# Rows of the last two strips placed by one-hots on chip, with more expert weights prepared between products

## The chip, the cores and the metric

The kernel runs on one core of a Trainium2 chip. TensorE (PE) multiplies matrices and has a sequence of weight loads of its own (PEld); VectorE (DVE), ScalarE (ACT) and GpSimd (POOL) work element by element; SyncE (SP) issues most transfers. Every engine works through its own list of instructions in order and waits on semaphores; transfers run on 16 DMA engines that all queues share. The metric is the device time of one execution in microseconds.

## The reference, cut to what matters

```python
N, C, E, F, K = 4096, 256, 8, 512, 2
A = adj + eye(N); d = rsqrt(A.sum(1))
x = x + elu(((A * d[:, None] * d[None, :]) @ layernorm(x)) @ w)
z = layernorm(x)
logits = z @ gate_w + gate_b
vals, idx = top_k(logits, 2); weights = softmax(vals)
x = x + sum over the 2 chosen experts e of weights[e] * (relu(z @ w1[e] + b1[e]) @ w2[e] + b2[e])
```

`w1` is 8 matrices of 256 x 512, `w2` 8 of 512 x 256. All is float32.

## The kernel before, in words

**Graph layer.** The 4096 rows are 8 strips of 512 (32 tiles of 128). The adjacency matrix is 64 blocks of 512 x 512, multiplied in the order of a table written by hand (`ORDER`, steps 0 to 63). A float32 product is made of three with the operands split into a high and a low part; ACT makes the high parts of a block (L740), DVE the low parts (L917, the "split"), PE the product (L1187), SP fetches blocks ahead into a ring. When all blocks of a strip are done, the strip (a "unit"; the last strip is two units of two tiles, `left` and `right`) is finished: exponential and relu on ACT (L763, L769), `x2` on DVE (L972, L974), row moments on DVE, normalising on ACT (L780, the result is `xh`), transposes on PE (L1221), copies on ACT (L790), gate logits on PE (L1234). `plan.script` lists all this by step, and every engine walks through the same list and takes what is its own.

**Routing.** Strips are grouped in six routes, `ROUTES = [(7, 6), (5, 4), (1,), (0,), (3,), (2,)]`. For a route DVE picks the two best experts of every row (`choose`, L1015 to L1032), PE counts the rows ahead of each in its expert (`ranks`, L1247 to L1252), DVE adds that up to a place (`order`, L1039 to L1053), and POOL sends each row's number and weight (a note of 8 bytes) to its place in DRAM, by an indirect transfer for each tile and choice (`send_notes`, L672): 64 in all, 8 each for the last four routes. An expert has a region of 4096 places. Once all notes have landed they are read back as pages of 128 (L712); `slots()` finds which pages hold rows and gives them to 71 slots (`owner`, L1062 to L1074), PE brings the notes into slot order with one-hot matmuls (L1293, L1297), and `tables()` writes the tables `ids`, `dst`, `gates`, `tile_expert` and `due` (L1081 to L1086). `tables()` is DVE's last call in this stage.

**Weights.** The 16 expert matrices (512 KB each; 0 to 7 in this list are `w1`, 8 to 15 `w2`) are fetched by SP to a staging place (L537, `fetch`), copied rounded by ACT (L808, the high part), and DVE subtracts (L1092, `low_part`). They lie where the graph layer's operands were, so most must wait for the products. `BETWEEN` names the steps of fetch, high and low part of the first ones; the others come after the products, `STAGED` names their staging places (4 pieces of `ring_end` and 2 of `sum_v`, which a later matrix takes over after the low part of the earlier), and `AFTER` says where DVE's low parts stand:

```python
STAGED = [0, 1, 2, 3, 4, 5, 0, 1, 2, 3, 4, 5, 0]
BETWEEN = [(41, 42, 43), (41, 43, 44), (45, 46, 47)]
AFTER = ((3, 4, 5), (6, 7), (8, 9, 10, 11, 12, 13, 14, 15))
```

Behind the last fetch SP loads the biases, repeated over all partitions (`b1a`, `b2a`, L634, L635). The stage ends when every engine is done and SP's loads are in.

**Experts.** 71 rounds, one for each slot of 128 rows: POOL gathers rows (L1417) and adds results to DRAM (L1431); PE transposes (L1527), multiplies by `w1` (L1516), transposes h (L1547), multiplies by `w2` (L1539); DVE adds the bias to h (L1476), makes low parts (`xgl` L1483, `hl` L1495) and adds the second bias (`plain`, L1490).

## Time and profile before

| what | value |
|---|---|
| median of three runs | 826.33 us |
| lowest, highest | 824.81, 830.72 us |
| the profiled execution | 827.79 us |
| its span in the trace | 825.8 us |
| mean granted PE clock | 0.935 |
| busy: PE, DVE, ACT, POOL | 87, 62, 47, 38% |

The profiled execution is one more execution; what lies around its span is 2.0 us. Rows of the trace are in microseconds from the start of the span. Busy shares are means over stages with different limits, so the stages are looked at apart.

### The profile page before, as it was taken

The page shows a single profiled execution, that of the slowest core. Times are in us where ns is not written, and L with a number is a line of the kernel's source. Part 1 is how long each engine was busy: PE and PEld are TensorE (multiplying, and loading weights), DVE is VectorE, ACT ScalarE, POOL GpSimd, SP SyncE. Part 2 cuts the span into 40 slices and gives each one's busy share as a digit, 9 for nine tenths or more (in the row PEclk, how much of TensorE's full clock was granted, in tenths as well). Part 3 has the DMA queues.
Part 4 walks back from the last instruction along what each step waited for, and adds up shares of the span by engine and source line. Part 5 has one row for each costly group of instructions (what it writes and reads, how often), then busy time and mean ns, then how long its engine had stood idle before and what let it go on. Part 6 is the DMA issues. An engine that isn't in the chain of part 4 may idle for free. (4 is left out here: it accounts for less than half of the span.)

```text
span 825.8 us, 16204 instructions
## 1 busy us (share of the span) xinstructions
PE 718.9 (87%) x5436; PEld 682.2 (83%) x5437; DVE 515.1 (62%) x1045; ACT 391.3 (47%) x549; POOL 317.8 (38%) x418
## 2 busy tenths in 40 slices
PE   4879789999999999999999940189999999999980
PEld 4869789999999999999999940178888888888870
DVE  3666766687785856777765777045656656656650
ACT  3767664646455555675556363023333333433430
POOL 3000000000000001223487878247777777777740
PEclk9899999999999999999999955589999999999995
DMA  9986888776667677566899679324444444444436
GB/s 334 403 359 260 331 327 315 291 264 241 262 221 274 229 278 296 180 231 243 290 148 210 124 200 245 94 58 71 71 72 69 76 69 71 76 65 75 76 43 212
DMA packets 55991, 160.12 MB, mean 194 GB/s; under 512 B 7360, under 2 KB 37184, under 8 KB 43328
## 3 DMA queue, kind: packets, MB, share of 16 engines
q1 hardware_dynamic: 38896, 136.89, 48.9%
q0 software_dynamic: 15904, 19.35, 14.6%
q10 hardware_dynamic: 1136, 3.15, 1.2%
q8 instruction: 35, 0.57, 0.3%
q14 instruction: 20, 0.16, 0.1%
HBM read 141.20 MB, written 22.35 MB: 198 GB/s over the span
## 5 line engine op out<-in xcount | busy, mean ns | idle before, releaser
L1187 PE MATMUL ps_prod<-w1r,w2r 128*128 128x256 f32 x1664 | 309.1, 286 | 10.4 <-DVE w2r L917 6.6
L1187 PEld LDWEIGHTS ps_prod<-w1r,w2r 128*128 128x128 f32 x1664 | 264.4, 194 | 11.1 <-DVE w2r L917 7.1
L1187 PE MATMUL ps_prod<-w1l,w2r 128*128 128x256 f32 x832 | 237.1, 285 | 0.0
L917 DVE TENSOR_TENSOR w2r<-raw,w2r 128x2048 fp32r<-128x2048 f32 x55 | 126.0, 2292 | 79.4 <-ACT w2r L740 79.1
L740 ACT ACTIVATE w2r<-raw 128x2048 fp32r<-128x2048 f32 x55 | 105.2, 1912 | 123.8 <-PE ps_prod L1187 101.0
L1187 PEld LDWEIGHTS ps_prod<-w1l,w2r 128*128 128x128 f32 x832 | 161.4, 194 | 0.0
L1431 POOL DMA_INDIRECT sums<-yo,dst x71 | 112.8, 1588 | 45.2 <-ACT yo L1460 41.2
L696 POOL MEMSET eb<- 128x256 f32 x1 | 0.3, 317 | 298.2 <-DVE w1l L942 298.2
L1455 ACT ACTIVATE hr<-ps_ht 128x512 fp32r<-128x512 f32 x71 | 42.7, 602 | 117.4 <-PE ps_ht L1547 117.4
L672 POOL DMA_INDIRECT notes<-note,place x64 | 82.5, 1288 | 24.1 <-issue 18.9
L1539 PE MATMUL ps_o<-w2r,hr 128*128 x284 | 85.6, 302 | 3.6 <-issue 2.0
L1417 POOL DMA_INDIRECT xg<-rows,ids x71 | 70.6, 994 | 30.7 <-issue 21.1
L1539 PE MATMUL ps_o<-w2l,hr 128*128 x284 | 80.2, 283 | 0.0
L1539 PE MATMUL ps_o<-w2r,hl 128*128 x284 | 80.1, 282 | 0.0
L1187 PE MATMUL ps_x<-w1r,w2r 128*128 128x256 f32 x384 | 72.1, 287 | 3.4 <-DVE w2r L917 3.4
L1495 DVE SCALAR_TENSOR_TENSOR hl<-ps_ht,hr 128x512 fp32r<-128x512 f32 x71 | 49.1, 692 | 38.8 <-ACT hr L1455 38.8
L1187 PEld LDWEIGHTS ps_x<-w1r,w2r 128*128 128x128 f32 x384 | 61.7, 196 | 3.6 <-DVE w2r L917 3.6
L1516 PE MATMUL ps_h<-w1r,xgr 128*128 x142 | 62.6, 441 | 2.1 <-DVE xgl L1483 1.0
L1490 DVE TENSOR_TENSOR plain<-ps_o,b2a 128x256 f32<-128x256 f32 x71 | 30.2, 426 | 53.2 <-PE ps_o L1539 53.2
L1539 PEld LDWEIGHTS ps_o<-w2r,hr 128*128 128x128 f32 x284 | 53.7, 189 | 11.4 <-issue 6.1
L1450 ACT ACTIVATE xgr<-ps_xt 128x256 fp32r<-128x256 f32 x71 | 27.4, 386 | 72.2 <-PE ps_xt L1527 72.2
L1476 DVE TENSOR_TENSOR h<-ps_h,b1a 128x512 f32<-128x512 f32 x71 | 49.1, 691 | 18.3 <-PE ps_h L1516 17.9
(183 smaller groups left out, 1310.6 us busy)
## 6 DMA issues: line engine op xcount, KB each, us to landing
raw<-adj_in SPq DMA_DIRECT2D x55, 1024.0 KB, 6.7
raw<-adj_rows_in SPq DMA_DIRECT2D x18, 1024.0 KB, 8.0
spare_l<-adj_rows_in SPq DMA_DIRECT2D x9, 1024.0 KB, 7.7
spare_r<-adj_rows_in SPq DMA_DIRECT2D x8, 1024.0 KB, 7.7
spare_r<-adj_in SPq DMA_DIRECT2D x5, 1024.0 KB, 6.6
ring_end<-w_in SPq DMA_DIRECT2D x9, 512.0 KB, 8.4
acc<-x_in SPq DMA_DIRECT2D x8, 512.0 KB, 12.3
spare_l<-adj_in SPq DMA_DIRECT2D x4, 1024.0 KB, 7.0
```

The costliest lines, as they stand in the source:

```text
L672: pool.indirect_dma_start(notes, bass.IndirectOffsetOnAxis(ap=to, axis=0), note[:, route.u % NOTES, k, n, :], None).then_inc(notes_sent[ro ...
L740: act.activation(ar[:, b.n % 2, :, :], ring(b.slot), ACT.Copy).then_inc(a_high, 1)
L917: dve.tensor_tensor(al[:, b.n % 2, :, :], ring(b.slot), ar[:, b.n % 2, :, :].bitcast(F32), ALU.subtract).then_inc(a_low, 1)
L1187: last = pe.matmul(halves[b.group.half][:, i, :], lhs, rhs, start=(b.first and sub == 0 and i % 2 == 0 and q == 0), stop=(b.closes and sub ...
L1417: pool.indirect_dma_start(xg[:, q % RG, :], None, rows, bass.IndirectOffsetOnAxis(ap=ids[:, q:q + 1].bitcast(U32), axis=0)).then_inc(xg_lo ...
L1431: pool.indirect_dma_start(sums, bass.IndirectOffsetOnAxis(ap=dst[:, q:q + 1].bitcast(U32), axis=0), yo[:, q % 2, :], None, compute_op=ALU. ...
L1455: act.activation(hr[:, k, :], ps_ht[:, k, :], ACT.Relu).then_inc(h_high, 1)
L1476: dve.tensor_tensor(h[:, :], ps_h[:, k, :], b1a[:, bass.ds(e, 1), :].rearrange("p e f -> p (e f)"), ALU.add).then_inc(h_ready, 1)
L1490: dve.tensor_tensor(plain[:, 1 - k, :], ps_o[:, 1 - k, 0:C], b2a[:, bass.ds(e, 1), :].rearrange("p e f -> p (e f)"), ALU.add).then_inc(o_r ...
L1495: dve.scalar_tensor_tensor(hl[:, k, :], ps_ht[:, k, :], 0.0, hr[:, k, :].bitcast(F32), ALU.max, ALU.subtract).then_inc(h_low, 1)
L1516: last = pe.matmul(ps_h[:, k, :], lhs, rhs, start=(c == 0 and n == 0), stop=(c == KC - 1 and n == 2))
L1539: last = pe.matmul(ps_o[:, 1 - k, 0:C], lhs, rhs, start=(c == 0 and n == 0), stop=(c == KF - 1 and n == 2))
```

## The change

Seven edits, all around the end of the products:
- The last two routes send no notes. DVE ranks them (`rank` in place of `order`), `slots()` computes for their 8 tiles and 2 choices the slot and the lane of every row, `own_places` builds for each of the 16 pairs a one-hot of the lane (128 columns, `lane_hot`) and two of the slot, weighted by row number and gate (71 columns each, `slot_hot`), and PE adds their products into the same PSUM tables (`place_own`). Before, the notes of these routes came through DRAM.
- `slots()` is cut in two; `owners()` stands between the pairs of the two routes.
- Matrices 3 and 4 are fetched at steps 49 and 51 and prepared at steps 61 to 63; 11 instead of 13 are left for afterwards. All low parts stay on VectorE.
- A `w2` matrix is fetched with four neighbouring rows for a partition, one piece of 4 KB instead of four of 1 KB. The columns of h must stand in the same order, so DVE writes h with neighbouring elements 128 columns (512 bytes) apart.
- The biases are loaded behind the fetch of matrix 10 instead of behind that of matrix 15.
- ACT stores the last x2 amid the high parts, the last rows still behind the transposed copies; the exponential of the fifth route moves behind the normalising.
- POOL waits for the notes of the first four routes alone, and for the last x2, and loads the pages.

```diff
-STAGED = [0, 1, 2, 3, 4, 5, 0, 1, 2, 3, 4, 5, 0]
-
-BETWEEN = [(41, 42, 43), (41, 43, 44), (45, 46, 47)]
+STAGED = [0, 1, 2, 3, 4, 5, 0, 1, 2, 3, 4]
+
+BETWEEN = [(41, 42, 43), (41, 43, 44), (45, 46, 47), (49, 61, 62), (51, 62, 63)]
-AFTER = ((3, 4, 5), (6, 7), (8, 9, 10, 11, 12, 13, 14, 15))
+AFTER = ((5, 6), (7, 8), (9, 10), (11, 12, 13, 14, 15))
+BIASES = 10
+SLOT_HOTS = 7
...
         src = matrix(n)[0]
-        eng.dma_start(staged(n).rearrange("p (k f) -> p k f", f=src.shape[1]), src.rearrange("(k p) f -> p k f", p=P)
+        rows_of = "(p k) f -> p k f" if MATRICES[n][0] else "(k p) f -> p k f"
+        eng.dma_start(staged(n).rearrange("p (k f) -> p k f", f=src.shape[1]), src.rearrange(rows_of, p=P)
                       ).then_inc(weights_loaded[n], 16)
...
-        for route in routes[-2:]:
-            send_notes(route, 0)
         for q in range(NOTES):
-            pool.wait_ge(notes_sent[q], 16 * 2 * sum(v.count for v in routes[q::NOTES]))
+            pool.wait_ge(notes_sent[q], 16 * 2 * sum(v.count for v in routes[:-2][q::NOTES]))
+        pool.wait_ge(x2_ready, len(units))
         pool.dma_start(paged[:, :, :], pages).then_inc(notes_loaded, 16)
...
+            step(dve.scalar_tensor_tensor(ex[:, 3, :], ex[:, 0, :], float(P), region[:, 1, :], ALU.mult, ALU.subtract))
...
+            dve.wait_ge(exp_ready, len(routes))
+            step(dve.tensor_scalar(col[:, 2, :], col[:, 1, :], 1.0, None, ALU.add))
+            step(dve.reciprocal(heavy[:, 0, :], col[:, 2, :]))
+            step(dve.tensor_tensor(heavy[:, 1, :], heavy[:, 0, :], col[:, 1, :], ALU.mult))
+
+        def own_places(route):
...
+            for k in range(2):
+                for t in range(route.count):
+                    n, at = (route.at * 2 + k * route.count + t), route.at + t
+                    dve.tensor_scalar(lane_hot(n), consts[:, at_const["lane"]], spot[:, 0, k, at:at + 1], None, ALU.is_equal)
+                    if n >= SLOT_HOTS:
+                        dve.wait_ge(hots_used, n - SLOT_HOTS + 1)
+                    dve.tensor_scalar(slot_hot(n)[:, 0, :], consts[:, at_const["tile"]], spot[:, 1, k, at:at + 1],
+                                      number[:, route.tile + t:route.tile + t + 1], ALU.is_equal, ALU.mult)
+                    dve.tensor_scalar(slot_hot(n)[:, 1, :], consts[:, at_const["tile"]], spot[:, 1, k, at:at + 1],
+                                      heavy[:, k, at:at + 1], ALU.is_equal, ALU.mult).then_inc(hots_made, 1)
...
         choose(routes[-1])
-        order(routes[-1])
+        rank(routes[-1])
+        for n in AFTER[2]:
+            low_part(n)
         slots()
-        for n in AFTER[2]:
+        own_places(routes[-2])
+        owners()
+        own_places(routes[-1])
+        for n in AFTER[3]:
             low_part(n)
         tables()
...
+        def place_own(route):
+            for n in range(route.at * 2, (route.at + route.count) * 2):
+                pe.wait_ge(hots_made, n + 1)
+                pe.matmul(ps_slots[:, 0:NOTE, :], lane_hot(n), slot_hot(n), start=(n == 0), stop=False,
+                          skip_group_check=True).then_inc(hots_used, 1)
...
-                dve.tensor_tensor(h[:, :], ps_h[:, k, :], b1a[:, bass.ds(e, 1), :].rearrange("p e f -> p (e f)"),
+                dve.tensor_tensor(h.rearrange("p (c f) -> p f c", c=KF), ps_h[:, k, :].rearrange("p (f c) -> p f c", c=KF),
+                                  b1a[:, bass.ds(e, 1), :].rearrange("p e (f c) -> p (e f) c", c=KF),
                                   ALU.add).then_inc(h_ready, 1)
```

On DVE, from the last row moments to the first eviction behind the last product (`w2r<-raw` is the split of block 63, `w1l` a low part). Before:

```order
L1001 SCALAR_TENSOR_TENSOR shift<-mv,rstd 128x4
L917 TENSOR_TENSOR w2r<-raw,w2r 128x2048
...
L1053 TENSOR_TENSOR note<-note,col 128x4
L967 TENSOR_TENSOR acc<-ps_prod,acc 128x512 x2
```

Now:

```order
L1033 SCALAR_TENSOR_TENSOR shift<-mv,rstd 128x4
L1170 TENSOR_TENSOR w1l<-sum_v,w1r 128x1024
L949 TENSOR_TENSOR w2r<-raw,w2r 128x2048
...
L1086 TENSOR_TENSOR note<-note,col 128x4
L1170 TENSOR_TENSOR w1l<-sum_v,w1r 128x1024
L999 TENSOR_TENSOR acc<-ps_prod,acc 128x512 x2
```

One low part stands ahead of the last split, one behind the order step.

On ACT, from the relus of the last unit to the end of the stage (`col<-col` is the exponential of a route's weights, `w1r` and `w2r` are high parts, DMA rows are the stores). Before:

```order
L769 ACTIVATE acc<-acc,roots 128x256 x2
L808 ACTIVATE w1r<-ring_end 128x1024 x4
L795 ACTIVATE col<-col 128x4
L780 ACTIVATE xh<-acc,shift,rstd 128x256 x4
L790 ACTIVATE sum_v<-ps_x 128x512 x2
...
L808 ACTIVATE w1r<-sum_v 128x1024
L808 ACTIVATE w2r<-sum_v 128x1024
L808 ACTIVATE w2r<-ring_end 128x1024
L795 ACTIVATE col<-col 128x4
L808 ACTIVATE w2r<-ring_end 128x1024 x3
```

Now:

```order
L834 ACTIVATE w1r<-ring_end 128x1024
L863 DMA sums<-acc 128x2x256
L834 ACTIVATE w1r<-ring_end 128x1024 x2
L863 DMA sums<-acc 128x2x256
L834 ACTIVATE w2r<-ring_end 128x1024
L805 ACTIVATE xh<-acc,shift,rstd 128x256 x4
L821 ACTIVATE col<-col 128x4
...
L834 ACTIVATE w2r<-sum_v 128x1024 x2
L834 ACTIVATE w2r<-ring_end 128x1024
L821 ACTIVATE col<-col 128x4
L834 ACTIVATE w2r<-ring_end 128x1024 x3
```

The last exponential stands behind the high part of matrix 9 before, and behind that of matrix 11 now.

On SP, from the store of the last whole strip's rows to the end of the stage. Before:

```order
L579 DMA rows<-xh 128x4x256
L537 DMA ring_end<-w1_in 128x2x512 x4
L537 DMA sum_v<-w1_in 128x2x512
L537 DMA sum_v<-w2_in 128x4x256
L537 DMA ring_end<-w2_in 128x4x256 x4
L537 DMA sum_v<-w2_in 128x4x256 x2
L537 DMA ring_end<-w2_in 128x4x256
L634 DMA b1a<-b1_in 128x4096
L635 DMA b2a<-b2_in 128x2048
```

Now:

```order
L604 DMA rows<-xh 128x4x256
L562 DMA ring_end<-w1_in 128x2x512 x3
L562 DMA ring_end<-w2_in 128x1024
L562 DMA sum_v<-w2_in 128x1024 x2
L660 DMA b1a<-b1_in 128x4096
L661 DMA b2a<-b2_in 128x2048
L562 DMA ring_end<-w2_in 128x1024 x4
L562 DMA sum_v<-w2_in 128x1024
```

The biases have five fetches behind them in the queue, where they were last.

## Rows read from the trace of the kernel before

**Rows 1.** busy time by engine in stretches; columns stand in the first row.

```profile
core 0: us, PE busy (x) PEld busy (x) DVE busy (x) ACT busy (x) POOL busy (x), PEclk, DMA share, GB/s
480.00:500.00 20.00, 6.20 (x40) 5.51 (x40) 16.13 (x73) 11.31 (x16) 15.73 (x14) 0.50 0.81 185
500.00:520.00 20.00, 0.00 (x0) 0.00 (x0) 12.16 (x21) 5.28 (x5) 14.91 (x12) 0.50 0.92 225
560.00:580.00 20.00, 20.00 (x137) 17.81 (x136) 12.43 (x29) 7.30 (x17) 15.67 (x18) 1.00 0.46 77
```

**Rows 2.** the waits of PE, 440 to 540 us; total, times, longest.

```profile
PE ps_x L1293 <- DMA xe<-notes: 30.5, 1, 30.5
PE ps_prod L1187 <- DVE w2r L917: 0.2, 1, 0.2
```

**Rows 3.** timeline of POOL; start, length, engine, line, operation, [idle before <-releaser].

```profile
492.48 1.13 POOL L672 DMA_INDIRECT notes<-note,place  x1 [0.30 <-issue]
...
517.30 0.97 POOL L672 DMA_INDIRECT notes<-note,place  x1 [0.30 <-issue]
...
525.68 0.79 POOL L712 DMA_DIRECT2D xe<-notes  x1 [7.42 <-DMA notes<-note,place]
```

**Rows 4.** timeline of the SP queue at the end of the products.

```profile
470.11 2.64 SPq L537 DMA_DIRECT2D ring_end<-w_in  x4
...
472.79 1.83 SPq L537 DMA_DIRECT2D sum_v<-w_in  x2
...
505.93 0.44 SPq L634 DMA_DIRECT2D b1a<-b_in  x1
```

**Rows 5.** timeline of ACT, 480 to 520 us.

```profile
486.81 2.06 ACT L780 ACTIVATE xh<-acc,shift,rstd 128x256 f32<-128x256 f32 x4
...
513.84 1.06 ACT L808 ACTIVATE w2r<-ring_end 128x1024 fp32r<-128x1024 f32 x1 [0.41 <-DMA ring_end<-w_in]
```

**Rows 6.** timeline of DVE, 465 to 533 us.

```profile
467.48 2.29 DVE L917 TENSOR_TENSOR w2r<-raw,w2r 128x2048 fp32r<-128x2048 f32 x1
...
484.83 0.18 DVE L1015 TENSOR_TENSOR consts<-ps_y,gb 128x32 f32<-128x32 f32 x1
...
486.58 3.49 DVE L1092 TENSOR_TENSOR w1l<-ring_end,w1r 128x1024 fp32r<-128x1024 f32 x3
...
501.60 0.19 DVE L1067 TENSOR_TENSOR xe<-page_hot,ex 128x32 f32<-128x32 f32 x1
...
502.73 0.42 DVE L1074 TENSOR_SCALAR xe<-consts,find 128x71 f32<-128x71 f32 x2
...
504.21 4.62 DVE L1092 TENSOR_TENSOR w2l<-ring_end,w2r 128x1024 fp32r<-128x1024 f32 x4
...
531.97 0.23 DVE L1081 TENSOR_SCALAR ids<-ps_x 128x71 int32<-128x71 f32 x1 [15.81 <-PE ps_x L1297]
```

**Rows 7.** timeline of PE between the products and the experts.

```profile
489.83 3.55 PE L1234 MATMUL ps_y<-gw,sum_v 128*128 128x8 f32 x16
...
528.94 1.95 PE L1293 MATMUL ps_x<-xe 128*128 128x71 f32 x8 [30.55 <-DMA xe<-notes]
```

**Rows 8.** DMA issues; form, KB each, median us to landing.

```profile
b1a<-b_in SPq DMA_DIRECT2D x1, 2048.0 KB, 15.2
b2a<-b_in SPq DMA_DIRECT2D x1, 1024.0 KB, 18.5
```

**Rows 9.** one round of the expert loop, DVE then PE.

```profile
564.12 0.69 DVE L1476 TENSOR_TENSOR h<-ps_h,b1a 128x512 f32<-128x512 f32 x1 [0.17 <-PE ps_h L1516]
...
564.79 0.41 DVE L1483 TENSOR_TENSOR xgl<-ps_xt,xgr 128x256 fp32r<-128x256 f32 x1
...
565.89 0.43 DVE L1490 TENSOR_TENSOR plain<-ps_o,b2a 128x256 f32<-128x256 f32 x1 [0.69 <-PE ps_o L1539]
...
565.58 0.60 PE L1547 MATMUL ps_ht<-consts,h 128*128 128x128 f32 x4
...
565.94 0.48 PE L1516 MATMUL ps_h<-w1r,xgr 128*128 x1
```

More of the change, by code:

```diff
@@ L847, in _ @@
         relus(right)
[L848 to L850 removed]
+        high_part(next(late))
+        store_x2(left)
+        high_part(next(late))
+        high_part(next(late))
+        store_x2(right)
+        high_part(next(late))
         normalise_rows(left)
         normalise_rows(right)
+        weigh(routes[-2])
         turned_rows(left)
         turned_rows(right)
[L855 to L856 removed]
+        store_rows(left)
+        store_rows(right)
         for n in range(3):
@@ L1135, in _ @@
             low_part(n)
-        order(routes[-2])
+        rank(routes[-2])
         for n in AFTER[1]:
```

111 lines of the change are left out of this document (76 added, 35 removed).

## The prediction

> **What bounds the kernel now.** I read the slices of the page first, then the stretches around its hole, then who waited for whom, then each engine's timeline there. In the page's slices PE is full up to some 475 us and again from about 545 us; the expert rounds (3.60 us each) keep it busy 20.00 of 20 us [rows 1]. In between lies the hole: from 480 to 520 us PE works 6.2 us of 40, and its clock is granted at 0.50, the lower level of 1.2 GHz [rows 1]. One wait holds nearly all of it: the matmuls that build the slot tables wait 30.5 us for the pages of notes [rows 2]. POOL makes these one by one, 1.27 us from one issue to the next; note 48 of 64 is issued at 492.5, the last at 517.3, it lands only at 525.7 (7.42 us idle), and the load of the pages is issued then [rows 3]. PE follows at 528.94 and DVE writes the tables at 531.97 [rows 6, 7]. Two other things would end late if the notes were gone. The bias loads, issued from 505.9 on, take 15.2 and 18.5 us and land near 524.9 [rows 4, 8]; the last matrix lands at 513.84 [rows 5]. And DVE has its own serial work, busy 16.1 and 12.2 of two times 20 us [rows 1]. So the question is when DVE reaches its last step, the tables, in the new order.
>
> **The notes.** 16 of 64 note transfers go. POOL's last issue is then the one of 492.5 [rows 3]. With a landing of 7.4 to 10 us (DMA is busier there) the page load can be issued near 502; its path before, issue to first matmul, was 3.3 us [rows 3, 7]; I allow up to 9 beside the fetches: pages by 505 to 511. The path POOL to tables would by itself end near 509 to 515, some 17 to 23 us early. It no longer decides.
>
> **The biases.** They move from behind the last matrix to behind matrix 10. The first six late fetches were issued from 470.1 to 474.6 [rows 4]; the last two of them now wait for the low parts of matrices 4 and 3 on DVE (done by about 473.7: the split below ends at 470.9, one order step of nine short operations 1.6, one low part 1.2), so the biases are issued near 475 to 478, ahead of matrices 11 to 15. They cost what they did: 513.8 to 524.9, 11.1 us for 3.1 MB [rows 5, 8]. That takes the 524.9 out of the end, and puts 11 us in front of matrix 11. The row before shows that transfers of one queue go in order: b1a, issued right behind the last matrix, landed 7 us after it.
>
> **Two more matrices between products.** Two high parts on ACT (1.06 us each) stand in its waits for PE and cost nothing. The low part of matrix 3 stands on DVE straight ahead of the last split (467.48), for which PE already waited 0.2 us [rows 2, 6]: its 1.16 us (3.49 us for three [rows 6]) moves the last product and all behind it by 1.15 us. The low part of matrix 4 falls into DVE's idle time behind the last order step and costs nothing (if not, 1.2 us more). The two fetches (1 MB) are spread over steps in which no product waited for a load: nothing.
>
> **DVE, step by step.** The low parts cost 1.16 each, a dependent small step 0.23 (five between 501.60 and 502.73), a choose 1.75 (484.83 to 486.58) [rows 6].
> - The first choose ends at 486.6 + 1.15 = 487.7. Low parts 5 and 6: 490.1. The rank now waits for the transposes of both units, which PE does first and which wait for ACT's normalising (486.81, two engines long ready ahead of it [rows 5]): near 490.9. Low parts 7 and 8: 493.2.
> - The logits take 3.55 us from about 490.4 [rows 7]: 493.9. Choose: 495.7. Ranks on PE and DVE: 496.6. Low parts 9 and 10: 498.9. Twelve steps of slots(): 501.7.
> - There DVE waits for the last exponential, which on ACT stands behind the high part of matrix 11 (before it stood behind matrix 9). When does that land? Six matrices, the rows of one unit and the x2 of the last two are 4.2 MB from 470.1 on. Stretch 480 to 500 moved 185 GB/s at a share of 0.81 [rows 1], 228 at a full share: 18.4 us, 488.5. Biases 11.1: 499.6. The last rows, on the other queue, and matrix 11, 0.5 MB each, 2.3 us each: 504.2. The 4 KB pieces of w2 should give some of it back; the bound from below is no gap at all and 2 us less for half of the first group. I take 503, with 500.5 and 508 as ends. High part and exponential: 504.3, so DVE waits 2.6 us.
> - Three steps: 505.0. Then 48 new operations of 71 or 128 columns for the 16 one-hot pairs. The nearest row is two of 71 columns in 0.42 us, overlapped [rows 6]: 0.21 each is the safe upper side for 71; taking 0.18 as they follow one another without a wait gives 8.8 us; bounds 7.2 (0.15) and 12 (0.25). PE takes each pair with a matmul of 142 columns; four of 71 took 1.95 us at the same clock, 0.49 each [rows 7]; twice the columns can cost between 0.49 and 0.98. Up to 0.55 it keeps DVE's pace, and at 0.98 (15.7 us) it would end at 521 and set the end together with its last matmuls (3 us): 2 to 3 us more. I take 0.55, as only the columns grow and the weights, the same 128 by 128, stay. Owners, moved between the halves, 1.5: 515.3. Low parts 11 to 15, all landed by then (503 + 4 x 2.3 = 512): 5 x 1.16 = 5.8, 521.1.
>
> The tables then start at 521.1 instead of 531.97: 10.9 us less. Behind them nothing changes but the form of the h addition.
>
> **The h addition.** It writes 4-byte elements 512 bytes apart instead of in a row. No row shows such a write. In a round it ends at 564.81 and its transposes begin at 565.58; xgl ends at 565.20 and ps_h begins at 565.94; DVE then idles 0.69 us ahead of plain [rows 9]. So about 0.6 us of delay is free. The addition costs 0.16 us plus 1.04 ns per element (0.43 for 256, 0.69 for 512 elements [rows 9]). At one element per step as now it costs nothing; at twice the time per element it grows by 0.53 and is still hidden. I take nothing; the other end is a rival.
>
> **Sum.** The profiled execution took 827.79 us, 2.0 more than its span; 827.8 - 10.9 = 816.9. It lay 1.5 us over the median of the three runs, 826.33, so the forecast is 815.4.
>
> **Rivals.** (1) The bias jam is worse: matrix 11 lands at 508 to 512 and DVE stands still 5 to 9 us more, as stores, notes, pages and biases share the engines. For it: POOL's last note already needed 7.4 us beside the biases. Time: 819 to 823. Against: the row of 11.1 us for the biases included other traffic. (2) No jam: matrix 11 lands by 500.5, small operations at 0.15 us: 2.6 + 1.6 less, 811. (3) The pages or PE end last: PE at 0.98 us a pair, or the pages after 518: 818 to 820. (4) Slower than before: the scattered write of h. Place: every one of 71 rounds on DVE. Price: at three times the time per element the addition grows by 1.07, 0.47 over the slack, times 71 = 33 us: 849; at four times 70 us. It decides from about 2.1 times the time per element on; a net loss needs 2.5 times. Against it: no row of this trace charges a write for where it lands; but none lands this far apart either. The Trainium skill ("SBUF — State Buffer", the note on cachelines) speaks against this edit: consecutive accesses run at full rate within a 16-byte line and pay when each goes to a new one, which here each element does. By that rule this rival happens if the penalty is more than about one more element time. (5) The change does not do what it says: the longer w2 pieces land no sooner. That alone costs 1 us at most, inside the range.
>
> **Chances.** Forecast (812 to 818) 0.60; rival 1 0.16; rival 2 0.08; rival 3 0.07; rival 4 0.07; anything else 0.02. A range of 811 to 822 leaves out rival 4 and the tails of 1 and 2. A measurement of this kernel can tell about 1% (8.3 us) from no change; faster by over that means under 818.1: all of rival 2, nearly all of the forecast, a bit of rival 3, 0.68. Within it 0.24, slower 0.08.
>
> **What would show it.** In the changed profile: POOL's last note near 493; the wait of PE for the pages gone or short; one gap of DVE of 1 to 5 us inside slots(), with ACT's high part of matrix 11 waiting for a load just ahead; the pairs at 0.5 to 0.6 us; low parts 11 to 15 in one piece and the tables right behind them near 521; PE waiting 1.4 us instead of 0.2 for the last split; h at 0.69 us. It is wrong if the tables wait for PE, if a low part behind the pairs waits for a load, or if h grows beyond 1.3 us.

## The result

The changed kernel takes 823.92 us in the median of nine runs (823.18 to 824.97), beside 828.76 us for the kernel before on the same chip (824.81 to 830.72): the ratio is 0.9949, 95% interval 0.9934 to 0.9965. That is 0.5% faster, within what counts here as no change. The forecast was 815.4 with a range of 811 to 822, so the time lies outside it: the notes stopped deciding as described, but 8.5 us of the sum did not come. The ratios are those on record, not quotients of the two medians (here 0.9942). All figures are of executions in one state; one of run 15 (833.24 us) fell in a slower one and is left out.

The profiled execution of the change took 824.23 us with a span of 822.3. Its stretches, columns as in [rows 1]:

```profile
480.00:500.00 20.00, 8.24 (x59) 7.44 (x56) 17.38 (x67) 11.88 (x19) 9.49 (x10) 0.56 1.02 239
500.00:520.00 20.00, 10.50 (x32) 8.02 (x32) 16.11 (x72) 5.38 (x6) 0.79 (x1) 0.50 0.56 185
560.00:580.00 20.00, 20.00 (x136) 17.87 (x135) 13.65 (x30) 7.58 (x17) 15.53 (x18) 1.00 0.46 72
```

PE works 18.7 us of the 40 in the hole instead of 6.2, POOL is idle from 492 on, and DMA is full until 500 and half empty behind it. In the expert rounds DVE is busy 13.65 instead of 12.43 us, with each h addition at 1.10 instead of 0.69 us (below). The timeline of DVE from the last split to the tables:

```profile
468.38 1.22 DVE L1170 TENSOR_TENSOR w1l<-sum_v,w1r 128x1024 fp32r<-128x1024 f32 x1
469.51 2.29 DVE L949 TENSOR_TENSOR w2r<-raw,w2r 128x2048 fp32r<-128x2048 f32 x1
...
479.40 0.69 DVE L999 TENSOR_TENSOR acc<-ps_prod,acc 128x512 f32<-128x512 f32 x1 [2.18 <-PE ps_prod L1270]
...
506.82 0.17 DVE L1121 TENSOR_SCALAR col<-col 128x8 f32<-128x8 f32 x1 [3.24 <-ACT col L821]
...
507.47 0.29 DVE L1134 TENSOR_SCALAR eb<-consts,spot 128x128 f32<-128x128 f32 x1
507.67 0.31 DVE L1137 TENSOR_SCALAR xe<-consts,spot,number 128x71 f32<-128x71 f32 x1
507.89 0.31 DVE L1139 TENSOR_SCALAR xe<-consts,spot,heavy 128x71 f32<-128x71 f32 x1
508.12 0.28 DVE L1134 TENSOR_SCALAR eb<-consts,spot 128x128 f32<-128x128 f32 x1
...
519.27 4.63 DVE L1170 TENSOR_TENSOR w2l<-ring_end,w2r 128x1024 fp32r<-128x1024 f32 x4
523.81 1.23 DVE L1170 TENSOR_TENSOR w2l<-sum_v,w2r 128x1024 fp32r<-128x1024 f32 x1
524.94 0.23 DVE L1159 TENSOR_SCALAR ids<-ps_x 128x71 int32<-128x71 f32 x1
```

Read from the top: the low part of matrix 3 stands ahead of the last split; the last eviction of a product starts at 479.40 (475.88 before); DVE stands still 3.24 us inside slots() for the exponential; one pair of one-hots takes 0.65 us from start to start (507.47 to 508.12); the last five low parts run in one piece and the tables follow with no wait, at 524.94 instead of 531.97 [rows 6]. ACT, POOL and PE around the same places:

```profile
505.57 1.06 ACT L834 ACTIVATE w2r<-ring_end 128x1024 fp32r<-128x1024 f32 x1 [10.44 <-DMA ring_end<-w_in]
506.53 0.19 ACT L821 ACTIVATE col<-col 128x4 f32<-128x4 f32 x1
```

```profile
491.16 1.07 POOL L698 DMA_INDIRECT notes<-note,place  x1 [0.30 <-issue]
504.81 0.79 POOL L737 DMA_DIRECT2D xe<-notes  x1 [12.58 <-DMA notes<-note,place]
```

```profile
471.85 0.39 PE L1270 MATMUL ps_prod<-w1r,w2r 128*128 128x256 f32 x1 [1.75 <-DVE w2r L949]
...
514.88 5.38 PE L1376 MATMUL ps_x<-xe,xh 128*128 128x142 f32 x16 [1.24 <-DVE xe L1139]
```

ACT waits 10.44 us for matrix 11, and the exponential stands behind its high part. PE waits for DVE's one-hots and for no page of notes any more. And for the last split it now waits 1.75 us instead of 0.2 [rows 2]. What the stretches say of the time right behind that wait (PE's granted clock is the third column from the end):

```profile
471.00:472.00 1.00, 0.15 (x1) 0.15 (x2) 0.97 (x3) 0.00 (x0) 1.00 (x1) 1.00 0.50 166
472.00:473.00 1.00, 1.00 (x7) 1.00 (x8) 0.86 (x7) 0.00 (x0) 0.69 (x2) 0.67 1.12 303
473.00:474.00 1.00, 1.00 (x7) 1.00 (x7) 0.96 (x3) 0.00 (x0) 0.91 (x1) 0.50 1.10 128
...
475.00:476.00 1.00, 1.00 (x8) 1.00 (x7) 0.00 (x0) 0.00 (x0) 0.70 (x2) 0.62 1.03 313
476.00:477.00 1.00, 1.00 (x11) 1.00 (x10) 0.47 (x1) 0.00 (x0) 0.69 (x2) 1.00 1.00 375
```

PE issues 7 matmuls in a us instead of 11: after the pause the granted clock fell to 0.50, the lower level of 1.2 GHz, and came back some 3.5 us later, in the middle of the last product. From the end of the split (471.80) to the start of the last eviction 7.60 us go by; in the kernel before it was 6.11.

The bias loads, [rows 8] before:

```profile
b1a<-b_in SPq DMA_DIRECT2D x1, 2048.0 KB, 24.7
...
b2a<-b_in SPq DMA_DIRECT2D x1, 1024.0 KB, 28.6
```

They were issued at 475.5 and 476.1 and are off the end. A round of the experts, to be held against [rows 9]:

```profile
562.82 1.10 DVE L1568 TENSOR_TENSOR h<-ps_h,b1a 128x512 f32<-128x512 f32 x1 [0.18 <-PE ps_h L1609]
...
563.81 0.41 DVE L1576 TENSOR_TENSOR xgl<-ps_xt,xgr 128x256 fp32r<-128x256 f32 x1
564.59 0.43 DVE L1583 TENSOR_TENSOR plain<-ps_o,b2a 128x256 f32<-128x256 f32 x1 [0.38 <-PE ps_o L1632]
```

The addition takes 1.10 instead of 0.69 us, and DVE's idle time ahead of plain shrinks from 0.69 to 0.38. A steady round still takes 3.60 us. But from tables to the end of the span it is 297.4 us (822.3 less 524.94), and it was 293.8.

### The profile page after: what moved, and what is told of

The parts are those of the page before. It is cut to its first block and busy times, and to the rows that moved or that the text cites. A ratio compares the mean times of both kernels' runs of the same rounds, so it can differ in the third digit from the quotient of the medians.

```text
span 822.3 us, 16296 instructions
## 1 busy us (share of the span) xinstructions
PE 733.6 (89%) x5468; PEld 694.3 (84%) x5469; DVE 546.7 (66%) x1089; ACT 390.8 (48%) x549; POOL 296.2 (36%) x402
## 5 line engine op out<-in xcount | busy, mean ns | idle before, releaser
L1568 DVE TENSOR_TENSOR h<-ps_h,b1a 128x512 f32<-128x512 f32 x71 | 77.8, 1096 | 20.1 <-PE ps_h L1609 19.7
L698 POOL DMA_INDIRECT notes<-note,place x48 | 60.8, 1267 | 19.3 <-issue 14.3
L1609 PE MATMUL ps_h<-w1l,xgr 128*128 x142 | 57.0, 401 | 0.0
```

The lines of the kernel that those rows point to most:

```text
L698: pool.indirect_dma_start(notes, bass.IndirectOffsetOnAxis(ap=to, axis=0), note[:, route.u % NOTES, k, n, :], None).then_inc(notes_sent[ro ...
L1568: dve.tensor_tensor(h.rearrange("p (c f) -> p f c", c=KF), ps_h[:, k, :].rearrange("p (f c) -> p f c", c=KF), b1a[:, bass.ds(e, 1), :].rea ...
L1609: last = pe.matmul(ps_h[:, k, :], lhs, rhs, start=(c == 0 and n == 0), stop=(c == KC - 1 and n == 2))
```

## The experiments

All of them start from the changed kernel or from the kernel before; each ratio is to the kernel before on the same chip. "The expert part" is the span's end less the start of the tables. The summary first; the wait is PE's for the last split, "last eviction" the start of DVE's last addition of a product.

| kernel | median us | ratio, 95% interval | wait | last eviction | gap in slots() | tables | expert part |
|---|---|---|---|---|---|---|---|
| before (profiled run) | 828.76 | 1 | 0.2 | 475.9 | none | 532.0 | 293.8 |
| the change | 823.92 | 0.9949 (0.9934 to 0.9965) | 1.75 | 479.4 | 3.2 | 524.9 | 297.4 |
| 1 low part 3 behind the split | 822.32 | 0.9928 (0.9903 to 0.9953) | 0.2 | 474.4 | 7.5 | 524.5 | 295.3 |
| 2 exponential ahead | 820.24 | 0.9914 (0.9889 to 0.9939) | 1.3 | 478.1 | none | 521.9 | 294.9 |
| 3 both | 820.41 | 0.9899 (0.9867 to 0.9931) | 3.4 | 482.6 | none | 524.8 | 295.5 |
| 4 h in a row, 1 KB pieces | 821.52 | 0.9917 (0.9895 to 0.9940) | 4.4 | 481.0 | 2.1 | 525.2 | 294.4 |
| 5 = 3 + 4 | 815.34 | 0.9876 (0.9854 to 0.9898) | 0.2 | 475.7 | none | 518.1 | 294.0 |
| 6 = 3, h read at a stride | 817.19 | 0.9887 (0.9869 to 0.9906) | 0.2 | 474.7 | none | 517.0 | 297.3 |
| 7 before + pieces and scattered h | 835.94 | 1.0037 (1.0002 to 1.0071) | 2.1 | 480.7 | none | 536.7 | 297.0 |
| 8 the change, biases last | 817.94 | 0.9902 (0.9881 to 0.9923) | 1.3 | 476.1 | none | 518.3 | 295.2 |
| 9 = 5, loads one product earlier | 815.14 | 0.9856 (0.9834 to 0.9878) | 0.2 | 476.5 | none | 519.9 | 293.7 |
| 10 all but the one-hots | 830.57 | 0.9978 (0.9947 to 1.0009) | 4.6 | 485.0 | none | 534.2 | 294.7 |
| 11 the change, loads earlier | 825.32 | 0.9891 (0.9862 to 0.9920) | 1.8 | 480.1 | 6.3 | 528.6 | 295.2 |
| 12 = 9 with 4 KB pieces (its output is another) | 819.67 | 0.9823 (0.9793 to 0.9854) | 2.8 | 480.4 | none | 522.6 | 295.0 |
| 13 = 9, biases last | 818.40 | 0.9801 (0.9768 to 0.9834) | 4.8 | 483.3 | none | 525.6 | 294.4 |
| 14 = 5, last loads first | 818.09 | 0.9850 (0.9811 to 0.9890) | 0.2 | 474.9 | none | 519.3 | 295.4 |
| 15 = 5 again | 821.98 | 0.9905 (0.9874 to 0.9936) | 2.2 | 478.0 | none | 521.6 | 293.4 |

The kernel before took 828.14, 826.59, 833.07 and 830.82 us in the medians beside runs 1 to 4, 5/6/8/9, 10 to 13, and 7/14/15; so times of different groups aren't compared, only ratios, and those with care.

### The last split, the exponential, h: undone one by one

Run 1 moves the low part of matrix 3 behind the last split:

```diff
-BETWEEN = [..., (49, 61, 62), (51, 62, 63)]
+BETWEEN = [..., (49, 61, 63), (51, 62, 63)]
```

> The changed kernel with one number changed: the low part of matrix 3 stands behind the last split and its order step, not ahead of the split. In the changed kernel PE waited 1.74 us for that split, its granted clock then fell to 0.50 for some 3 us, and the last product ended 3.5 us later than before. Theory A (the wait made the clock fall): PE's wait is back at 0.2 to 0.6 us, the clock stays at 1.00 through the last product, and the last eviction starts near 476.3 instead of 479.4. Rival B (the late end of the product has another cause, such as loads): the clock falls anyway, the eviction comes 1.2 us earlier at most. For the whole time: if the gap of DVE in slots() is set by the transfer of matrix 11 (theory J), the 3 us are lost again in that gap, which grows from 3.24 to about 6 us, and the time changes by less than 1 us; if DVE's serial work sets the end (theory S), the kernel gains about 3 us: 821.

Run 2 leaves the split alone and weighs the last route ahead of matrix 11's high part, in ACT's program:

```diff
-        for n in range(3):
+        for n in range(2):
             high_part(next(late))
         weigh(routes[-1])
```

> The changed kernel with ACT's last exponential moved ahead of the high part of matrix 11, behind those of 9 and 10. Theory J (DVE waits in slots() only because the exponential stands behind matrix 11's high part on ACT): the gap of 3.24 us on DVE goes to 0, the pairs, the last low parts and the tables come 3.2 us earlier (tables near 521.7), and the kernel gains about 3 us: 821. Rival: the tables then wait for something else, pages, pairs on PE or the last matrices, and less than 1 us is gained; then a low part behind the pairs or the tables show a wait.

Run 3 does both:

> Both edits of the two kernels ahead together: low part of matrix 3 behind the last split, and the last exponential ahead of the high part of matrix 11. Theory J: the two together give 3.2 + 3.1 us, more than the sum of each alone (0 + 3.2), since without the gap the earlier start carries through: tables near 518.5, time near 817.7. The last matrix must have landed by its low part; in the changed kernel its high part ended at 513.7, and the last low part would start at 516.4, so nothing waits. Theory S: the sum of the two alone. Rival: the last matrices or the pages become the bound, and it gives 4 us or less.

Run 4 takes back the form of h and of the w2 fetches alone:

```diff
-        rows_of = "(p k) f -> p k f" if MATRICES[n][0] else "(k p) f -> p k f"
+        rows_of = "(k p) f -> p k f"
...
-                dve.tensor_tensor(h.rearrange("p (c f) -> p f c", c=KF), ps_h[:, k, :].rearrange("p (f c) -> p f c", c=KF),
-                                  b1a[:, bass.ds(e, 1), :].rearrange("p e (f c) -> p (e f) c", c=KF),
+                dve.tensor_tensor(h[:, :], ps_h[:, k, :], b1a[:, bass.ds(e, 1), :].rearrange("p e f -> p (e f)"),
                                   ALU.add).then_inc(h_ready, 1)
```

> The changed kernel with w2 fetched again in four pieces of 1 KB for a partition and h written in a row, as before the change. The scattered addition took 1.03 to 1.10 us instead of 0.69. Theory H (it costs only where a round is not PE bound: rounds 2 to 5 lost 2.1 us, and the four places where the loop turns about 0.25 us each): the expert stage from the tables to the end gets 3 us shorter (294 instead of 297.4 us), and h is at 0.69. The fetches of six matrices after the product are then of 1 KB pieces in part, and matrix 11 lands later by 1 to 3 us, all of it in DVE's gap: time 821 to 824. Rival (the 3 us of the expert stage come from a later rise of the clock that has nothing to do with h): the expert stage stays at 297 us, and the time is the same or 2 us more.

In run 1 PE's wait is 0.22 us and the last eviction comes at 474.40, 5.0 us earlier than in the change. Yet the tables start only 0.45 us earlier. The timeline of DVE shows where the rest went:

```profile
506.37 0.17 DVE L1121 TENSOR_SCALAR col<-col 128x8 f32<-128x8 f32 x1 [7.49 <-ACT col L821]
```

The gap grew from 3.24 to 7.49 us, since the exponential comes when matrix 11 has landed (ACT's high part at 505.11, after 13.1 us of waiting) and not when DVE is ready. Nor does matrix 11 land sooner for being fetched sooner. SP's four fetches with it in front, in run 1 and then in the change:

```profile
486.33 4.16 SPq L562 DMA_DIRECT2D ring_end<-w_in  x4
```

```profile
491.42 4.16 SPq L562 DMA_DIRECT2D ring_end<-w_in  x4
```

The issue is 5.1 us earlier and the high part starts 0.5 us earlier. So the late eviction and the late exponential don't add: the later of the two decides, which in the change is the exponential, and whoever removes the eviction's delay alone gets next to nothing. Run 2 removes the gap; its ACT and then DVE:

```profile
497.44 0.20 ACT L821 ACTIVATE col<-col 128x4 f32<-128x4 f32 x1 [2.03 <-DVE col L1065]
506.75 1.06 ACT L834 ACTIVATE w2r<-ring_end 128x1024 fp32r<-128x1024 f32 x1 [9.11 <-DMA ring_end<-w_in]
```

```profile
503.75 0.17 DVE L1121 TENSOR_SCALAR col<-col 128x8 f32<-128x8 f32 x1
```

The exponential is done 9 us ahead of matrix 11, which still lands at 506.7, and none of the low parts waits for it; the tables start 3.07 us earlier than in the change. In run 3 the two together should have given 5 us or more; the profiled execution has the tables at 524.81, no better than the change, while its six times reach from 816.91 to 823.45. Its ACT, and the stretches behind PE's wait of 3.4 us:

```profile
459.86 1.92 ACT L765 ACTIVATE w2r<-raw 128x2048 fp32r<-128x2048 f32 x1 [4.71 <-DMA raw<-adj_in]
```

```profile
473.00:474.00 1.00, 0.22 (x1) 0.23 (x2) 0.96 (x3) 0.63 (x2) 1.00 (x1) 0.59 0.00 0
474.00:475.00 1.00, 1.00 (x5) 1.00 (x6) 0.86 (x7) 0.00 (x0) 0.69 (x2) 0.50 0.42 146
...
479.00:480.00 1.00, 1.00 (x7) 1.00 (x6) 0.69 (x1) 0.00 (x0) 0.81 (x1) 0.50 1.29 144
```

Here a third thing shows: the load of adjacency block 62 landed 4.7 us after ACT was ready for it. That delays the split of block 62, the row moments behind it on DVE, and so the last split; PE waits, the granted clock falls, and the last product runs at 0.50 for 6 us (8.8 us from the split's end to the last eviction). The change has a small one of the same kind (ACT waits 1.73 us for that load), run 1 one of 1.35 us that made no wait of PE, run 4 a large one (4.43), run 2 none.

Run 4 has h in a row, and its expert part is 294.4 us, 3.0 less than in the change; the section on why the prediction missed works out how much of this is h.

### The parts together, and what the stride costs

Run 5 is run 3 with the edit of run 4. Run 9 is run 5 with

```diff
-                loads[max(b.n - 2, -1)].append(b)
+                loads[max(b.n - (3 if b.n >= 60 else 2), -1)].append(b)
```

> The kernel of the change with matrix 3's low part behind the last split, the last route's exponential ahead of matrix 11's high part, w2 fetched in 1 KB pieces and h added in a row. If the three causes are separate (the last split costs 2 to 3.5 us by way of the clock, the gap in slots() 3.2, the scattered h 1), nothing else being late: the wait for the last split 0.2 us, no gap in slots(), h 0.69 us, from tables() to the end of the span 294 instead of 297.4, and 817 us, some 7 below the change. Rival: the w2 pieces were hiding something, and high parts of the last matrices land 2 us or more later with the small pieces, which keeps the sum at 820 (as with the first two edits alone).

> The same kernel, with the loads of the adjacency blocks 60 to 63 issued one product earlier. In three of the profiles so far a load of block 62 that was issued behind the store of rows landed late: ScalarE waited 1.7 to 4.7 us for it, TensorE then waited 1.7 to 4.4 us for the last split, and its granted clock fell to 0.50 for 2 to 4 us. If that late load is what spreads this kernel's times over 817 to 823: ScalarE's wait for it gone, the wait for the last split under 0.5 us in the profile, no fall of the clock ahead of the last product's end, tables() at 518 to 521, the times within 2 us of each other and 815 to 817. Rival: the store of rows ahead of the load is not what makes it late (the queue's traffic is): the same wait and the same times as without this edit, within 1 us.

Run 6 is run 3 with

```diff
-                dve.tensor_tensor(h.rearrange("p (c f) -> p f c", c=KF), ps_h[:, k, :].rearrange("p (f c) -> p f c", c=KF),
-                                  b1a[:, bass.ds(e, 1), :].rearrange("p e (f c) -> p (e f) c", c=KF),
+                dve.tensor_tensor(h.rearrange("p (c f) -> p c f", c=KF), ps_h[:, k, :].rearrange("p (f c) -> p c f", c=KF),
+                                  b1a[:, bass.ds(e, 1), :].rearrange("p e (f c) -> p (e c) f", c=KF),
                                   ALU.add).then_inc(h_ready, 1)
```

> The kernel of the change with the low part of matrix 3 and the exponential moved as above, w2's 4 KB pieces kept, and h written in a row, while the two operands of its addition are read at a stride of 4 elements instead. The output is then a permutation that the second product doesn't expect (h's columns are out of order for w2). If the addition's 1.10 us comes of writes that lie 512 bytes apart: 0.7 us here. If any stride costs the same: 1.1 us. From tables() to the end of the span 294 in the first case and 295 to 297 in the second; the time 817 to 820.

(One remark in that text is mistaken: the values of h end in the same places as in the change, only in another order of time.) Run 8 is the change with one number, which moves the bias loads behind the last fetch:

```diff
-BIASES = 10
+BIASES = 15
```

> The kernel of the change with the two bias loads behind the last fetch of a matrix (they stand ahead of matrix 11's there). If the 11 us of their traffic are what makes matrix 11's high part end at 506.5: it ends by 500, the gap in slots() is gone, tables() comes 3 us earlier (522) and the time is 821 if the biases still land ahead of the expert rounds. Rival: the biases are then issued near 500 and land 18 to 28 us later, at 518 to 528, and the low part of matrix 15 or the first h waits for them: 824 or more.

Run 5 is the first to come where the forecast was: 815.34 us. Its DVE:

```profile
467.35 2.29 DVE L949 TENSOR_TENSOR w2r<-raw,w2r 128x2048 fp32r<-128x2048 f32 x1
...
518.14 0.23 DVE L1159 TENSOR_SCALAR ids<-ps_x 128x71 int32<-128x71 f32 x1
...
527.81 0.69 DVE L1568 TENSOR_TENSOR h<-ps_h,b1a 128x512 f32<-128x512 f32 x1 [3.22 <-PE ps_h L1608]
```

The tables start 6.8 us earlier than in the change, and the expert part is 3.4 us shorter. Run 9 gave the same (815.14, four values), with no block waited for in either profile, so it doesn't tell what its earlier loads are worth.

The addition of h between 600 and 780 us, as runs 5 and then 6 have it (least, median, greatest ns):

```profile
L1568 DVE TENSOR_TENSOR h<-ps_h,b1a x49: 691/692/695, 601.9 to 778.0; 128x512 f32<-128x512 f32 x49
```

```profile
L1568 DVE TENSOR_TENSOR h<-ps_h,b1a x49: 1060/1089/1092, 602.9 to 779.7; 128x512 f32<-128x512 f32 x49
```

So a price of this size doesn't need 512 bytes between writes: with the write in a row and both operands read 16 bytes apart it is the same, 1.09 us beside 1.10. Run 6 doesn't tell which of its two operands costs (one lies in PSUM), and no run has a write at a smaller stride. Run 6's median is 1.9 us above run 5's on the same chip, with overlapping intervals; in that are the price of h and what the pieces may give.

Run 8 lands the last matrices sooner and needs no earlier exponential: ACT's high part of matrix 11 starts at 496.32 instead of 505.57, the gap is gone, the tables start at 518.34 with low part 3 where the change has it, and no first h waits for a bias (b1a is loaded in 12.1 us instead of 24.7). PE waited 1.34 us for the last split and the granted clock stayed at 1.00. It gains 0.5% on the change by ratio. The bias jam of the forecast is thus shown to be the whole of the gap.

### Without the one-hots; the loads; the pieces

Run 10 is the kernel before with the five matrices between products, the new order of fetches, the 4 KB pieces, the scattered h, and the exponential ahead of matrix 11. GpSimd sends all notes, as in [rows 3]; the low parts of matrices 9 and 10 stay behind slots(), and the order of ACT's stores and of the fifth route's exponential is as before.

> The kernel before with every edit of the change but the one-hots: five matrices between products, the new order of fetches with the biases ahead of matrix 11, w2's 4 KB pieces, the scattered h; the last route's exponential ahead of matrix 11, and the notes of all six routes still sent by GpSimd. If the one-hots carry the gain, since the notes' way through memory ends last without them: TensorE waits for the notes of the last route again, tables() at 530 to 533, and 828 us, as before or 1 more (h costs 1). Rival: the high and low parts moved between products are worth something by themselves: tables() at 526 or earlier and 822 or less.

```profile
531.22 1.95 PE L1297 MATMUL ps_x<-xe 128*128 128x71 f32 x8 [26.49 <-DMA xe<-notes]
```

PE waits 26.5 us for the pages and the ratio is 0.9978 with 1 inside its interval. The nearest kernel with the one-hots is run 2 (on another chip), which has the exponential moved too, at 0.9914: the two intervals (0.9947 to 1.0009 and 0.9889 to 0.9939) don't meet. Without the one-hots no gain can be told. In run 10's profile ACT waited 6.32 us for block 62 and POOL 8.50 for DVE's part of the notes, so its tables (534.2) are later than the notes alone would make them.

Run 11 is the change with the edit of run 9 alone, run 12 is run 9 with 4 KB pieces of w2, run 13 is run 9 with BIASES = 15.

> The kernel of the change with one edit: the loads of the adjacency blocks 60 to 63 are issued one product earlier, ahead of the store of rows that waits for GpSimd's and ScalarE's part. If the 1.74 us wait for the last split in the profile of the change was 1.3 of the low part and the rest of a late load, and the fall of the granted clock came with the rest: the wait is 1.34 us, the clock stays at 1.00 to the end of the last product, tables() comes 2 us earlier (523), the times 821 to 822. Rival: the load is not what matters, the clock falls in some executions whatever ScalarE waited: 824 and the same scatter as the change.

> The kernel with the low part of matrix 3, the exponential and the loads moved, w2 fetched in 4 KB pieces, and h added in a row. The hidden values then stand in another order than w2's rows, so the second product multiplies other pairs: the work is the same, the output is not. It prices the pieces alone, beside the same kernel with 1 KB pieces (815.1). If the pieces give nothing, since no fetch is waited for at the end: 815. If they free the queues for the last fetches or for the gathers of the first rounds: 814 or less. The fetches of w2 should land 1 to 2 us sooner than with 1 KB pieces in either case.

> The kernel with matrix 3, the exponential, the loads, 1 KB pieces and h in a row, and with the two bias loads behind the last fetch as well. VectorE has no gap from the last choose() to tables() in that kernel as it is, so ending the high parts earlier should give nothing: 815, the same within 1 us, unless the biases end later than tables() and the first h waits for them, which the profile would show as a wait for b1a (then 817 or more).

In these three profiles loads landed late: the adjacency loads between 425 and 480 took 21.5 to 26.5 us to landing, and 10.2 to 18.8 in the profiles of the change and of run 9. It isn't the chip alone, as run 10 was on the same one and has 14.8 to 19.0. Runs 11 to 13 share the earlier loads, but so does run 9. What made them late stays open. In run 13 ACT waits for the last block, and PE for the split behind it:

```profile
470.82 1.91 ACT L765 ACTIVATE w2r<-raw 128x2048 fp32r<-128x2048 f32 x1 [11.31 <-DMA raw<-adj_in]
```

```profile
475.11 0.58 PE L1270 MATMUL ps_prod<-w1r,w2r 128*128 128x256 f32 x1 [4.79 <-DVE w2r L949]
```

The edit had moved block 62 ahead of the store of rows for which SyncE waits until 446, but block 63 still stood behind it. So my expectation for the loads fell in runs 11 and 13: ACT waited for block 62 there all the same (2.75 and 1.38 us), and for block 63 besides (7.41 and 11.31). Run 11's wait of PE was 1.8 us, not 1.34, and its gap in slots() 6.3 us; its clock stayed at 1.00 through the last product. One product earlier it had fallen to 0.50 at 459.8 for some 3.5 us, though PE had waited nowhere over 0.4 us; ahead of that, from 456.6 to 458.9, PE had only short matmuls of 8 to 32 columns:

```profile
458.00:459.00 1.00, 1.00 (x10) 1.00 (x11) 1.00 (x2) 1.00 (x2) 1.00 (x1) 1.00 0.97 307
460.00:461.00 1.00, 1.00 (x6) 1.00 (x6) 1.00 (x2) 1.00 (x2) 0.79 (x1) 0.50 0.63 102
```

So not every fall of the clock follows a wait, and the cause of this one isn't known. Runs 12 and 13 don't differ beyond their intervals. The fetches issued between 484 and 506 land after 16.2 us with 4 KB pieces in run 6 and after 17.1 with 1 KB pieces in run 5 on the same chip (medians of four), 16.8 in run 12 on another: no gain from the longer pieces that the times can show.

### What stayed open: late by its issue, or by the traffic?

Run 14 is run 5 with

```diff
-                loads[max(b.n - 2, -1)].append(b)
+                loads[max(b.n - (4 if b.n >= 62 else 3 if b.n >= 60 else 2), -1)].append(b)
```

> The kernel with matrix 3, the exponential, 1 KB pieces and h in a row, and with the loads of the last two adjacency blocks ahead of the store of rows for which SyncE waits until 446: they are issued some 15 us sooner. If the late load of a last block is what makes TensorE wait for the last split and what spreads the times: neither ScalarE nor TensorE waits over 0.3 us there, the granted clock stays at 1.00 through the last product, tables() comes at 518 to 520, and the times are 814 to 816 with a spread of 2, or 1.5% below the kernel before on whatever chip. Rival: the loads land later by as much as they are issued sooner, since the queue's traffic sets it: no difference from the same kernel without the edit, and a spread of 5 again.

> The kernel with matrix 3, the exponential, 1 KB pieces and h in a row once more, beside the one with earlier loads on the same chip: 0.9876 of the kernel before as in its first run if that ratio holds from chip to chip; a load of block 62 lands late in some of its executions, which then take 3 to 5 us more than its fastest.

The SyncE queue of run 14, and its PE:

```profile
427.07 5.26 SPq L623 DMA_DIRECT2D raw<-adj_in  x3
```

```profile
468.85 0.39 PE L1270 MATMUL ps_prod<-w1r,w2r 128*128 128x256 f32 x1 [0.21 <-DVE w2r L949]
```

With the last loads issued 14 us or more sooner, no engine waited for a block behind 450 us in the profile, PE waited 0.21 us and the clock stayed up; its pair on the same chip (run 15) had block 62 late by 3.35 us and PE waiting 2.24. Run 14 took 815.49 to 820.93 us, run 15 816.79 to 827.77: the medians are 3.9 us apart, though the two intervals overlap (0.9811 to 0.9890, 0.9874 to 0.9936). Part of what the issue gained was lost again on the way, as the rival had it: the adjacency loads between 425 and 480 took 19.4 to 22.5 us to landing in run 14 and 11.8 to 19.5 in run 15. All in all this favours the earlier issue and doesn't show it, as runs 2, 5, 6, 8 and 9 have no late block either, without this edit. As for the spread, both expectations fell. Run 14 keeps one of 5 us, where I had expected 2. And the profiled execution of run 15, with its late block and its fall of the clock, took 816.79 us, the least of all; so the late block is not what made the others longer. What does isn't settled, as only one execution of each kernel is profiled.

Run 7, last, is the kernel before with the 4 KB pieces and the scattered h:

> The kernel before with w2's 4 KB pieces and the scattered h alone. The notes still end last, so sooner landings of w2 give nothing: tables() at 532 as before. The h addition takes 1.1 instead of 0.69 us, and from tables() to the end of the span 295 to 297 instead of 293.8 go by: 1 to 3 us slower than before. Rival: the addition's 0.4 us are hidden in every round, and the time is the same within 0.5 us.

It is slower than before, by 0.4%; in its profile the notes end last as ever, and the h addition costs 1.10 us. The tables come at 536.7 and not at 532: a block is late again (ACT waits 4.13 us), POOL waits 3.76 us for DVE's part of the notes and issues the last one 1.9 us later than before, and then waits 10.2 instead of 7.4 us for it to land. The expert part is 3.1 us longer than in the profile of before; how much of that is h's, the next section works out.

## Why the prediction missed

Held against its own steps:

- **The notes no longer decide: right.** POOL's last note is issued at 491.16 (forecast 492.5), pages are loaded from 504.81, and PE doesn't wait for them. Run 10 beside run 2 shows that the gain hangs on this step. (The 1.27 us from one note to the next is the usual distance; over the last 16 the mean is 1.55. Nothing in the sum rests on it.)
- **The biases jam matrix 11: the mechanism was right, its size was not.** The forecast had matrix 11 landing at 503 and the exponential done at 504.3; ACT's high part starts at 505.57, the exponential ends at 506.7 and DVE goes on at 506.82. These 2.5 us are the largest miss ahead of the tables. The gap is only 3.24 instead of 2.6 because DVE itself was ready 1.9 us later than forecast. Run 8 shows the jam to be the cause of the gap, run 2 that it can be sidestepped by the order on ACT.
- **Low part 3 costs 1.15 us: right for the low part, wrong for the last eviction, and without weight here.** In runs 2 and 8, with no block late, PE waits 1.34 us for the split instead of 0.22 and its clock stays at 1.00: the forecast of 1.4. In the change the wait was 1.75, and the last eviction came 3.5 us late, 2.4 more than forecast. 1.5 of these are the last product at half the clock (7.60 us instead of 6.11 behind the split), 0.4 the longer wait, and 0.5 lie ahead of it, where the profiles differ by 4 us among themselves. At the tables it cost nothing, since the exponential came later still: run 1 has the last eviction 5.0 us earlier and its tables 0.45. It counts once the gap is gone, as in run 3.
- I had costed a wait of PE at its length, and set no end of the range for its clock. The trace of before has rows on this, among the first products, which the prediction doesn't use:

```profile
93.09 0.58 PE L1187 MATMUL ps_prod<-w1r,w2r 128*128 128x256 f32 x1 [5.12 <-DVE w2r L917]
...
123.10 0.38 PE L1187 MATMUL ps_x<-w1r,w2r 128*128 128x256 f32 x1 [3.42 <-DVE w2r L917]
...
150.93 0.38 PE L1187 MATMUL ps_prod<-w1r,w2r 128*128 128x256 f32 x1 [1.28 <-DVE w2r L917]
```

```profile
94.00:95.00 1.00, 1.00 (x7) 1.00 (x7) 0.96 (x2) 1.00 (x2) 0.00 (x0) 0.50 0.93 137
125.00:126.00 1.00, 1.00 (x7) 1.00 (x6) 0.90 (x2) 1.00 (x1) 0.00 (x0) 0.50 1.02 426
151.00:152.00 1.00, 1.00 (x9) 1.00 (x10) 0.31 (x1) 1.00 (x2) 0.00 (x0) 1.00 0.33 66
```

After the waits of 5.12 and 3.42 us the clock fell to 0.50 for 3 to 4 us, after that of 1.28 it stayed at 1.00.

- **48 operations at 0.18 us: mis-sized.** The 16 pairs with the owners between them took 11.8 us instead of 10.3 (0.65 a pair, 0.22 an operation). My nearest row said 0.21 each, and I went below it for a reason that no row bore out. (48 x 0.18 is 8.6; the 8.8 of the sum are 16 pairs at 0.55.) PE kept the pace, as forecast.
- **Low parts 11 to 15 in one piece, tables right behind: right** (5.67 us, forecast 5.8).
- The sum up to the tables: 2.5 for matrix 11 and the exponential behind it, 1.5 for the pairs, 0.2 less for the small steps and low parts: 3.8 us late, 524.94 instead of 521.1.
- **The h addition costs nothing: this step failed, by another way than rival 4.** At 1.10 us it is 1.8 ns per element instead of 1.04, 1.76 times; that is below my decision point of 2.1, and steady rounds take 3.60 us as before. The Trainium skill ("SBUF — State Buffer", the note on cachelines) says that accesses which each go to a new 16-byte line pay. The trace agrees: 0.41 us more for 512 elements, and as much in run 6 for reads 16 bytes apart. What the forecast left out is where rounds aren't steady. Where the loop of 16 rounds turns (four places, two long rounds each) the change takes 34.0 us for eight rounds and before 33.0. And the first rounds run at half the clock until it rises, 9 to 13 us behind the tables in most profiles. Between the first and the second h 4.9 us go by in the change, in run 6 and in run 7, 3.3 in runs 1 and 8. In the first three the clock rose some 15 us behind the tables, in the other two after 10. PE's first transposes waited 0.8 us for h in all five (0.5 in run 5 with h in a row), so this wait doesn't tell them apart. Over all profiles the expert part is 294.7 to 297.4 us with the stride (nine profiles, mean 295.8) and 293.4 to 295.4 without (eight, mean 294.3). Six of the nine have the early clock, and their mean is 295.1. So about 1 us is the price of h, and 2 more go with the late clock in the execution that was profiled. That the late clock comes of the stride is not shown: three of the nine profiles with the stride have it, none of the eight without.
- **The base.** The forecast took off 1.5 us because the profiled execution of before lay above the median of three runs; the median of nine was 828.76, above it. This is the remaining 1.5 us of the miss, less 0.3 for the change's own profile.

Together 3.8 + 3.5 + 1.5 - 0.3 = 8.5 us. So the steps that failed are the landing of matrix 11 (taken at 503, 2.5 us too early), the 48 operations (1.5 us too short) and the h addition, put at nothing where the stretch behind the tables grew by 3.5 us, about 1 of it by h. Of the rivals the bias jam is the one whose mark, a longer gap, shows, though far from the 5 to 9 us it named; rival 5, that the longer pieces give nothing, is what runs 5, 6 and 12 favour. The range was too narrow upwards because each term's ends were taken alone: four misses of 1.2 to 3.5 us in one direction don't fit between 815 and 822.

## What to carry to other kernels

Ahead of a join, where one engine waits for another, only the later of two delays counts: ask which one it is before you price either, and expect that removing the earlier one alone gives nothing. Find the next late thing (here an exponential behind a high part on ScalarE) and move it in the same edit. A wait of TensorE ahead of a dense stretch may cost more than its length: here the stretch took 1.3 to 2.7 us more where the clock fell, and rows of the same trace, however far from the place, can show what the clock did after waits of other lengths. A slack worked out from a steady round says nothing of the rounds in which a loop turns or starts. And a load whose issue stands behind a store that waits for another engine can be late in some executions; look at it when a kernel's times scatter, but hold the profiled execution's own time against the others before you blame it.

## What the runs showed of the hardware

- **The granted clock after a wait of PE** between dense products stayed at 1.00 after 1.28 us (before, at 150.93), 1.34 (runs 2 and 8), 1.52 (run 10, at 465.54) and 1.81 (run 11). It fell to 0.50 after 1.75 in the change, after 3.42 and 5.12 in the trace of before, and with every wait of 2.1 to 4.8 us ahead of the last product (seven profiles). It stayed down for 3 to 7 us, and the way from the split's end to the last eviction grew from 6.1 us to between 7.4 and 8.8. In run 11 it fell once with no wait over 0.4 us ahead of it.
- **A DVE addition of 512 float32 elements** takes 0.69 us with all operands in a row, 1.10 with writes 512 bytes apart, 1.09 with reads 16 bytes apart: 0.41 us in either case.
- **DVE's one-hot of 71 columns** with two scalars taken from memory (0.31 us each by itself) follows its neighbour after 0.22 us; the three operations of a pair take 0.65 us.
- **The same 1 MB load** between 425 and 480 us took 8.9 to 19.5 us to landing in thirteen profiles, 19.4 to 22.5 in run 14 and 21.5 to 26.5 in runs 11 to 13, in nearly the same program. These four issue the last loads earlier, but so does run 9 (12.1 to 18.8); run 10, on the chip of runs 11 to 13, has 14.8 to 19.0.
- **A 512 KB load behind 3 MB of bias loads** hardly landed sooner for being issued sooner: issued at 486.3 in run 1, at 491.4 in the change and at 494.5 in run 3, its reader started at 505.1, 505.6 and 505.6. With the bias loads behind it (run 8, issued at 488.0) its reader started at 496.3.
